# Moving the block one-hots behind the group one-hots, and the lower-lane triangle into PSUM, in a graph network kernel

### What is the reference?

```python
# layer 0: two rounds of a normalised neighbour sum
deg = segment_sum(ones, src); dinv = where(deg > 0, rsqrt(deg), 0)
for _ in range(2):
    y = segment_sum((dinv[src] * dinv[dst])[:, None] * y[dst], src)
x = layernorm(x + y)
# layer 1: a gated message for every edge
gate = silu(edge_attr @ W1.T + b1) @ W2.T + b2 + sum(emb[z[src]] * (emb[z[dst]] @ adaptW.T))
agg = segment_sum(gate * x[dst] * (cutoff(weight) * mult[dst])[:, None], src)
x = layernorm(layernorm(x + agg / clip(segment_sum(mult[dst], src))) * gamma + beta + x)
```

### Which lines change?

`put_blocks` moves behind `make_hots` in VectorE's step. The triangle is written once, by a matmul with the identity, into PSUM bank 4, and the rank instruction reads it there as float32 in place of the bfloat16 tile in SBUF. `deg_ps` moves from bank 4 into bank 2, behind `seen_ps`.

```diff
-        deg_ps = bank(4, LANES, NB)
+        deg_ps = bank(2, LANES, NB, BATCH * NB)
+        earlier_ps = bank(4, LANES, LANES)
...
             for ps in (pair_ps, seen_ps.rearrange("p c b -> p (c b)"), deg_ps):
                 nc.tensor.matmul(ps, none[:, 0:ps.shape[0]], none[:, 0:ps.shape[1]], start=True, stop=False, skip_group_check=True)
+
+            nc.tensor.matmul(earlier_ps, ident[:, :], earlier[:, :], start=True, stop=True, skip_group_check=True).then_inc(S["earlier_put"], 1)
...
-                        V.scalar_tensor_tensor(same[:, c, :], brow_r[:, k, c * LANES:(c + 1) * LANES], room_r[:, k, c, 0:1], earlier[:, :],
+                        V.scalar_tensor_tensor(same[:, c, :], brow_r[:, k, c * LANES:(c + 1) * LANES], room_r[:, k, c, 0:1], earlier_ps,
                                                ALU.is_equal, ALU.mult, accum_out=ahead_r[:, k, c:c + 1]).then_inc(S["ranked"], 1)
...
             dve.wait_ge(S["rows_stored"], 32)
+            dve.wait_ge(S["earlier_put"], 1)
             for m in range(2):
                 put_blocks(m, m)
...
                 sort_step(it, k, odd, times, back=not (isinstance(it, int) and it == k == 0))
+                if not (isinstance(it, int) and it < LAG):
+                    make_hots(it, k, odd, times)
                 wait(dve, S["deg_done"], it * RING + k - 4)
                 put_blocks(it * RING + k + 2, (odd * RING + k + 2) % (2 * RING))
-                if not (isinstance(it, int) and it < LAG):
-                    make_hots(it, k, odd, times)
```

More of the change, by code:

```diff
@@ L326, in build @@
             couple_done couple_read rest_made prod_made added over_summed acc_step step late_made late_done
-            ostep dstep root_arg root_done parts_made hot_made adj_done adj_copied hot_copied turn_done turn_copied col_done many_made ends_in
+            ostep dstep root_arg root_done parts_made hot_made adj_done earlier_put adj_copied hot_copied turn_done turn_copied col_done many_made ends_in
             ends_stored otab_made otab_stored over_blank over_in over_hot over_counts over_adj over_used
```

### What did one profiled run look like?

The page is one execution under the profiler, slowest core; times in us unless marked ns, Lnnn a source line. Parts: engine busy times, 40 slices in busy tenths (PEclk is TensorE's granted clock), DMA queues, the critical chain, the costliest instruction groups (busy, mean ns, idle before and its releaser), DMA issues. The chain is left out here.

```text
span 1866.9 us, 64008 instructions
## 1 busy us (share of the span) xinstructions
PE 1432.0 (77%) x21084; PEld 1205.7 (65%) x21084; DVE 1477.7 (79%) x6467; ACT 1082.3 (58%) x2282; POOL 1201.0 (64%) x1191
## 2 busy tenths in 40 slices
PE   4877888888788888788888884677748888888870
PEld 4654666676666667566667664577647777777770
DVE  9787999999999999999989996213077777777775
ACT  0233877777777777777677675560025555555550
POOL 6277777777777777777777777600026666666660
PEclk9999878778888777877777776788979999999995
DMA  6698555545655655655554555882547777777760
GB/s 235 202 319 254 158 171 170 172 146 167 177 156 170 172 158 166 174 160 155 178 167 146 176 178 218 288 285 97 220 126 226 220 224 223 227 223 228 222 185 13
DMA packets 276000, 352.47 MB, mean 189 GB/s; under 512 B 46072, under 2 KB 242826, under 8 KB 275844
## 3 DMA queue, kind: packets, MB, share of 16 engines
q1 hardware_dynamic: 241524, 294.33, 52.8%
q10 hardware_dynamic: 7200, 33.95, 5.0%
q0 software_dynamic: 27120, 22.03, 4.0%
HBM read 208.79 MB, written 141.34 MB: 188 GB/s over the span
## 5 line engine op out<-in xcount | busy, mean ns | idle before, releaser
L653 POOL DMA_INDIRECT records<-rec_r,pos_r x810 | 842.3, 1040 | 286.1 <-issue 236.9
L727 ACT ACTIVATE edges_or_nodes<-keys_or_work 128x1024 fp8e4<-128x1024 bf16 (+1 forms) x163 | 183.5, 1126 | 243.3 <-issue 136.4
L735 ACT ACTIVATE edges_or_nodes<-banks 128x1024 fp8e4<-128x1024 bf16 x325 | 312.6, 1015 | 2.4 <-PE banks L919 2.1
L911 PEld LDWEIGHTS banks<-keys_or_work 128*128 128x128 bf16 x1300 | 140.9, 122 | 263.5 <-DVE keys_or_work L1285 187.1
L911 PE MATMUL banks<-keys_or_work 128*128 128x128 bf16 x1300 | 181.1, 297 | 166.6 <-ACT keys_or_work L731 101.0
L1207 DVE SCALAR_TENSOR_TENSOR same<-brow_r,room_r,earlier 128x128 bf16<-128x128 f16 x810 | 276.0, 341 | 0.0
L1000 PE MATMUL banks<-arena 125*128 125x81 bf16 x3900 | 258.7, 199 | 11.8 <-DVE meta_or_parts L1441 10.0
L668 POOL TENSOR_TENSOR room_or_got<-room_or_got 128x256 f32<-128x256 f32 (+1 forms) x163 | 118.1, 725 | 227.3 <-ACT room_or_got L786 223.9
L919 PE MATMUL banks<-ident,keys_or_work 128*128 128x128 bf16 x2600 | 241.8, 266 | 29.3 <-ACT edges_or_nodes L735 29.1
L1285 DVE TENSOR_TENSOR keys_or_work<-iota_g,kcur 128x1024 bf16<-128x1024 bf16 x325 | 210.0, 688 | 64.1 <-ACT edges_or_nodes L727 36.9
L1003 PE MATMUL banks<-arena 125*128 125x32 bf16 x3900 | 251.2, 178 | 0.0
(11 more groups left out here) (199 smaller groups left out, 2691.8 us busy)
## 6 DMA issues: line engine op xcount, KB each, us to landing
arena<-ones_dram SPq DMA_DIRECT2D x325, 192.0 KB, 2.9
ones_dram<-edges_or_nodes SPq DMA_DIRECT2D x162, 384.0 KB
records<-blank ACTq DMA_DIRECT2D x50, 663.0 KB, 8.6
arena<-records SPq DMA_DIRECT2D x325, 102.0 KB, 3.0
arena<-adj_dram SPq DMA_DIRECT2D x39, 832.0 KB, 8.1
brow_r<-bucket_dram SPq DMA_DIRECT2D x162, 160.0 KB
edges_or_nodes<-records SPq DMA_DIRECT2D x54, 465.0 KB
adj_dram<-keys_or_work SPq DMA_DIRECT2D x162, 128.0 KB
```

Of the source, the lines that this page charges most:

```text
L653: pool.indirect_dma_start(reach, bass.IndirectOffsetOnAxis(ap=pos_r[:, r, c:c + 1], axis=0), rec_r[:, r, c, :], None).then_inc(stored[r], 16)
L727: nc.scalar.activation(wide_s[:, k, 0:of, 0:GROUP * LANES].rearrange("p u (s l) -> p u s l", s=GROUP), hot[:, 2 * k:2 * k + of, 0, :, :].r ...
L735: nc.scalar.activation(wide_s[:, k, p, GROUP * LANES:], turned_ps(p), ACT.Copy, saturate=False).then_inc(S["turn_copied"], 1)
L911: last = nc.tensor.matmul(counts_ps[:, PAIR_G * p + t // 2, :], hot[:, 2 * k + p, 1, :, t // 2 + t % 2 * 2], hot[:, 2 * k + p, 0, :, t // ...
```

### How fast was the old version?

| what | before |
|---|---|
| device time, median of 3 runs (lowest, highest) | 1872.56 us (1868.09, 1875.37) |
| the profiled execution: its own time, its span | 1868.66 us, 1866.9 us |
| busy over the span: PE, DVE, ACT, POOL | 77%, 79%, 58%, 64% |
| 400 to 1100 us: DVE, POOL, PE, ACT busy | 642.55, 541.14, 584.64, 520.88 us |
| 1100 to 1200 us: DVE, POOL busy | 54.55, 78.37 us |
| batches of the loop in 400 to 1100 us (`put_blocks` executions) | 104 |
| granted clock of PE in 400 to 1100 us | 0.78 |

### Faster or slower?

New time over old: 0.9862, so faster.

The kernel with the change takes 1847.08 us (median of 4 runs, 1844.22 to 1849.72) against 1872.63 us for the kernel before (4 runs, 1868.09 to 1875.37): 25.5 us less, a ratio of 0.9862 with a 95% interval of 0.9838 to 0.9885. The profiled execution took 1846.01 us, its span is 1844.3 us.

What follows compares the result with a forecast made beforehand. GpSimd's back-to-back scatters were taken to bound the kernel; the reorder counts about 0 and shorter scatters save 8 us, so 1872.6 - 8 gives about 1865 us, 8 in 10 between 1838 and 1886.

Steps and rivals of the forecast that it cites:

- What sets the end: Scatter loop: GpSimd's scatters, 1.33 us each, 6.67 us per batch of five, set the pace; VectorE finishes some 25 us ahead.
- The rank instruction's share: Scatters beside VectorE's rank instruction: losing its second SBUF input shortens each by 0.01 us, 8 us over 810 scatters.
- Most of that excess belongs to `hot`, which stays: Mean scatter, 1.03 us against 0.96 undisturbed: most of the 0.07 us excess comes from the two `hot` instructions and remains.
- The reorder: VectorE's step: `hot` reaches TensorE 0.42 us earlier, blocks later; GpSimd waits for neither, so about 0.
- The way to a slower kernel: Rank instruction some 60 ns slower from PSUM, five times a batch: 49 us, 25 hidden, 1896 us; slower given 0.23.

### Why was the prediction right on the cause and too small?

- **What sets the end: right.** The prediction held that GpSimd's back-to-back scatters set the loop's pace and VectorE runs ahead. With one scatter of five left out of the kernel before, the loop's pace fell from 6.72 to 6.49 us a batch and the time from 1868.8 to 1828.8 us, although VectorE's work was untouched.
- **Main cause of the 25.5 us: scatters became 31 ns shorter.** They fell from 1040 to 1009 ns, 25 us over 810 back-to-back scatters, and the last one ended at 1141 us instead of 1166. In 400 to 1100 us, per scatter, 22 ns came off beside the rank instruction (VectorE's, which reads the triangle) and 12 beside `hot` (VectorE's one-hots of the groups read back), and 8 came on beside another. Scatters that begin beside the rank instruction took 1.023 us while the triangle lay in SBUF and 0.959 us with it in PSUM. With the triangle in PSUM alone, in the old order, the kernel took 1831.9 us, 37 us less than before; with the same triangle as float32 in SBUF it took 1869.5 us, as before. (`deg_ps` was in its new bank wherever the triangle was in PSUM; its move was not run alone.)
- **The rank instruction's share, taken as 0.01 us a scatter, 8 us over 810: the mis-sized term.** Its share was 12.1 us over 521 scatters, 0.023 us each, 19 us over 810. The prediction gave nearly all of the 0.07 us by which the mean scatter exceeds an undisturbed one to `hot`, by one scatter of 1.48 us in each five; by that sum `hot` alone would make 0.1 us, more than there was. In the trace the scatters beside `hot` have a mean of 1.27 us. Pairing the scatters' starts with VectorE's instructions in the trace of before would have given the size: 179 of 521 began beside the rank instruction and only 99 beside `hot`.
- **Most of that excess belongs to `hot`, which stays: right on the share, wrong on staying.** `hot` made 30.7 of the 44.5 us by which the scatters of 400 to 1100 us exceeded 0.955 us each before. It stayed, its cost did not: after the change it was 25.1 us. With the triangle alone in PSUM the excess beside `hot` fell from 30.7 to 16.6 us, with the order alone to 9.6. What a collision costs hangs on where in `hot` the scatter begins, since a held one ends 0.83 to 0.85 us after that instruction, and every change of pace or order moves it.
- **The reorder, taken as about 0: wrong in both directions.** Alone, with the triangle in SBUF, it gave 19 us (1849.9 us). On top of the triangle in PSUM it cost 12 to 15 (1831.9 to 1847.1 us). In the latter case both engines go at 6.59 us a batch, GpSimd 9.2 us behind throughout, and VectorE's `srct_r` (a one-hot of a batch's edges over the blocks) takes 490 ns where it took 368 with the triangle alone. Those 0.12 us are as much as the paces differ by. Moving that instruction brought its time back, but uncovered a wait that cost 0.34 us a batch and took the pressure off GpSimd. So where the loss sits is shown, and whether `srct_r` causes it stays open. With GpSimd relieved of a fifth of its scatters, the kernel before and the kernel after both ran at 6.5 us a batch.
- **The way to a slower kernel, a rank instruction 60 ns longer from PSUM, did not come:** it took 334 ns instead of 341.

So the cause that was forecast is at work, some twice as large as taken (19 us against 8). What brings the whole to 25.5 us, the changed cost of `hot`, `srct_r` and the order, was not foreseen: alone the two parts gave 37 and 19 us, and together less than the first.

The Trainium skill, page SBUF — State Buffer, section Who interferes with whom, says that a VectorE instruction with two SBUF inputs contends with a GpSimd instruction that reads SBUF, and one with a single SBUF input, in an ordinary mode, does not. The trace agrees: 1.023 us a scatter with two, 0.959 with one. It also shows an instruction with one tensor input that meets the scatter: beside `srct_r`, 35 scatters of the kernel after took 1.071 us. No run here shows why that one does.

### What carries over to other kernels?

Where one engine issues back to back all through a stage, its instruction's length sets the end, so look at what lengthens it: pair its starts with what the other engines were doing, and compare the lengths class by class. A constant operand of a much-used VectorE instruction can move to a free PSUM bank, and if that takes away its second SBUF input, the GpSimd work beside it can get shorter; here it was 0.06 us a scatter. Try the parts of such a change singly: two parts that both shift where engines collide do not add up, and here the triangle alone was 12 to 15 us better than both. And judge a lengthened instruction by when the next one starts: here one of two such instructions delayed nothing.

### What did the runs show of the hardware?

- The holding goes both ways. A scatter that begins inside `hot`, VectorE's 0.7 us instruction with two SBUF inputs, takes up to 1.49 us instead of 0.96, and a held one ends 0.83 to 0.85 us after that instruction does. And `slane_r` (the one-hots of the records' lanes), an instruction with one tensor input, takes 0.23 to 0.25 us at most times, but 0.30 to 0.48 where it begins 0.3 to 0.5 us before a scatter's end, and then it ends within about 0.02 us of that end; all eight traces show it. Earlier and later in a scatter it is not lengthened.
- Longer isn't always later. The instruction behind `slane_r` starts 0.16 us after it whether it is lengthened or not. A lengthened `srct_r`, 0.55 us instead of 0.37, does hold up the next one: it starts after 0.48 us instead of 0.30.
- Two engines that seldom had to wait for each other settled into a fixed pattern: the lag was 9.2 us from batch 12 to 144 in the kernel after, 4.4 to 4.8 from batch 24 on with the triangle alone.
- TensorE's granted clock in 400 to 1100 us went from 0.78 to 0.87 with the change; these are means over its two levels, half and full speed (1.2 and 2.4 GHz). The time doesn't go with it: the clock is 0.82 in the faster kernel with the triangle alone, and 0.86 in the slower one with the order alone.
